# A graph-attention layer's second aggregation moved into the experts' loop, with node tiles of 125

## What was changed

Tiles become 125 nodes and super-tiles 500, so that 160 tiles and 40 super-tiles hold the nodes exactly; the edge window stays 128. Loads and stores of rows are issued as two DMAs (112 and 13 partitions). The separate stage 3 is gone: `phase_aggregate` serves layer 1 only, and `x2_table` is removed. The experts' loop prepares three super-tiles at once: for super-tile i it runs the expert steps, for i+1 layer norm and routing, for i+2 the weighted sums, and for the group behind it the scores; gathers go out earlier still. The destination logit of each edge is gathered by a second indirect DMA (8 bytes an edge) in place of transposing the selection matrix and multiplying; the scaling of the gathered rows goes from one VectorE operation per group to one ScalarE operation per tile. `h_hi` and `h_lo` get two buffers each, and the order on TensorE becomes: first matrix of step k+1, second matrix of step k, output matrix of step k-1. The unrolled body of the hardware loop has four super-tiles, where it had two.

```diff
-TILE = 128
+TN = 125
+WIN = 128
...
-    SROWS = P * SUPER
-    NSUPER = -(-N // SROWS)
-    TAIL = N - (NSUPER - 1) * SROWS
+    SROWS = TN * SUPER
+    NSUPER = N // SROWS
...
-        phase_aggregate(locals(), 2)
         phase_experts(locals())
...
+def move_rows(eng, out, in_, done):
+    for rows in (slice(0, 112), slice(112, TN)):
+        eng.dma_start(out[rows], in_[rows]).then_inc(done, 16)
...
+            def gather(s):                                   # GpSimd
+                g, b = s.group(4), s.group_ring(4)
...
+                for j in range(GROUP):
+                    pool.indirect_dma_start(gat[b][:, j, :], None, table,
+                                            bass.IndirectOffsetOnAxis(ap=sources[b][:, 0, j:j + 1], axis=0)).then_inc(gathered[b], 16)
+                    pool.indirect_dma_start(adg[b][:, j, :], None, logits_of,
+                                            bass.IndirectOffsetOnAxis(ap=sources[b][:, 1, j:j + 1], axis=0)).then_inc(gathered[b], 16)
...
+            def scale_rows(s, more, first):                  # ScalarE
+                g, b = s.group(more), s.group_ring(more)
+                act.wait_ge(ex_ready, g + 1)
+                for j in (first, first + 1):
+                    nc.scalar.activation(gat[b][:, j, 0:D], gat[b][:, j, 0:D], ACT.Copy,
+                                         scale=ex[:, j, 0:1]).then_inc(scaled, 1)
...
+            def aggregate(s, q):                             # VectorE
+                j, r = s.at(2), s.ring(4, 2)
+                t0 = SUPER * s.ring(2, 2)
...
+                for t in (2 * q, 2 * q + 1):
+                    ins = nc.vector.scalar_tensor_tensor(out=res[r][:, t, :], in0=own[:, t, 0:D], scalar=wt[:, 2, t0 + t:t0 + t + 1],
+                                                         in1=res[r][:, t, :], op0=ALU.mult, op1=ALU.add)
+                fresh.link(ins)
+                dve.wait_ge(sums_ready, 4 * j + 2 * q + 2)
+                for t in (2 * q, 2 * q + 1):
+                    ins = nc.vector.scalar_tensor_tensor(out=res[r][:, t, :], in0=quarters[0:TN, 2 + t % 2, :],
+                                                         scalar=wt[:, 1, t0 + t:t0 + t + 1],
+                                                         in1=res[r][:, t, :], op0=ALU.mult, op1=ALU.add)
+                ins.then_inc(x2_part, 1)
...
+            def slot(s):                                     # TensorE
+                ahead, later = has_super(s.at(1)), has_super(s.at(2))
+                odd = s.q % 2 == 1 and has_group(s.group(3))
+                even = s.q % 2 == 0 and has_group(s.group(2))
+                for e in range(NE):
+                    dense(0, s, e, 1, "fW1")
+                    dense(1, s, e, 0, "fW2")
+                    out(s, e)
+                    if e == 0 and even:
+                        own_sums(s)
+                    if e == 2 and ahead:
+                        turn_z(s)
+                    if e == 3:
+                        if ahead:
+                            route(s)
+                        if later:
+                            sums(s, 0)
+                    if e == 4:
+                        if ahead:
+                            add_parts(s)
+                        if later:
+                            sums(s, 1)
+                    if e == 5 and odd:
+                        turn_scores(s)
+                    if e == 6:
+                        if ahead:
+                            turn_shares(s)
+                        if odd:
+                            turn_runs(s)
+                    if e == 7 and ahead:
+                        add_bias(s)
...
+        def slots(eng, slot):
+            for i in range(-4, 4):
+                slot(Slot(i // 4, i % 4))
+            with eng.Fori(1, NSUPER // 4 - 1) as turn:
+                for q in range(4):
+                    slot(Slot(turn, q))
+            for i in range(NSUPER - 4, NSUPER + 1):
+                slot(Slot(i // 4, i % 4))
```

More of the change, by code:

```diff
@@ L542, in phase_edge_by_edge @@
         edges = T("edges", [1, E, 2], I32)
[L543 to L544 removed]
+        parts = T("parts", [TN, 2, H])
+        first = T("first", [TN, 2, H])
         src_row = T("src_row", [1, COLS])
@@ L881, in weigh @@
                 if u == 6:
-                    sums = small[:, SUM:SUM + 2 * R].rearrange("p (j s h) -> p s j h", j=GROUP, s=2)
+                    sums = small[0:TN, SUM:SUM + 2 * R].rearrange("p (j s h) -> p s j h", j=GROUP, s=2)
                     dve.wait_ge(wsum_ready, g + 1)
@@ L1018, in phase_experts @@
-        h_lo = [T(f"h{l}_lo", [P, KH, SUPER * P], F32R) for l in (1, 2)]
+        res = [T(f"res{b}", [TN, SUPER, D]) for b in range(4)]
+        own = T("own", [TN, SUPER, COLS])
+        gat = [T(f"gat{b}", [P, GROUP, COLS]) for b in range(2)]
+        adg = [T(f"adg{b}", [P, GROUP, 2]) for b in range(2)]
+        sources = [T(f"sources{b}", [P, 2, GROUP], I32) for b in range(2)]
+        ad_index = windows[:, :, 1]
+        sel = T("sel", [P, GROUP, TN])
+        sc = T("sc", [P, 2, GROUP])
@@ new lines, in phase_experts @@
+        rep = T("rep", [P, GROUP])
+        rows_t = T("rows_t", [GROUP, 2, P])
+        news = T("news", [GROUP, P + 1])
+        pen = T("pen", [GROUP, P + 1])
+        run = T("run", [GROUP, P])
+        back_t = T("back_t", [GROUP, P])
+        mx = T("mx", [P, GROUP])
+        first_edge = T("first_edge", [P, GROUP])
+        df = T("df", [P, 2, GROUP])
+        ex = T("ex", [P, GROUP, 2])
+        wt = T("wt", [TN, 3, GROUP])
+        z = T("z", [TN, SUPER, D])
+        z_hi = [T(f"z_hi{b}", [P, KD, W], F32R) for b in range(2)]
@@ new lines, in phase_experts @@
+        z_lo = [T(f"z_lo{b}", [P, KD, W], F32R) for b in range(2)]
+        stats = T("stats", [TN, SUPER, 6])
+        mv = T("mv", [TN, SUPER, 2])
+        vare = T("vare", [TN, SUPER])
+        rstd = T("rstd", [TN, SUPER])
+        logit = T("logit", [TN, SUPER, NE])
+        top1 = T("top1", [TN, SUPER])
+        tot = T("tot", [TN, SUPER])
+        share = [T(f"share{b}", [TN, SUPER, NE]) for b in range(2)]
+        share3 = T("share3", [TN, SUPER, 2 * QUAD + NE], F32R)
+        shareT = T("shareT", [2 * QUAD + NE, W], F32R)
@@ L1081, in _, with load_x, load_own @@
-            ring(sp, NSUPER, load, stores_later(store, NSUPER))
-            for b in range(2):
-                sp.wait_ge(out_stored[b], 16 * (NSUPER // 2))
+            def load_x(s, more):
+                j, b = s.at(more), s.ring(4, more)
+                if has_super(j):
+                    wait_count(sp, out_stored[b], 32 * s.turns_of(4, more))
+                    move_rows(sp, res[b], tile_view(v["x"], j * SUPER, SUPER), x_loaded[b])
+            def load_own(s, more):
+                j = s.at(more)
+                if has_super(j):
+                    wait_count(sp, x2_part, 2 * j)
+                    move_rows(sp, own, tile_view(table, j * SUPER, SUPER), own_loaded)
@@ new lines, in store @@
+            def store(s):
+                j, b = s.at(-1), s.ring(4, -1)
+                if has_super(j):
+                    sp.wait_ge(y_taken, 2 * NE * (j + 1))
+                    move_rows(sp, tile_view(v["out"], j * SUPER, SUPER), res[b], out_stored[b])
+            def slot(s):
+                store(s)
+                load_x(s, 3)
+                load_own(s, 3)
+            slots(sp, slot)
+            for b in range(4):
+                sp.wait_ge(out_stored[b], 32 * (NSUPER // 4))
@@ L1125, in _ @@
-            experts(act, ahead, step)
+                elif e == 3:
+                    act.wait_ge(logitT_p, j + 1)
+                    nc.scalar.activation(logitT, misc[0:2 * NE, 0, 0:W], ACT.Copy).then_inc(logitT_ready, 1)
+                elif e == 5:
+                    act.wait_ge(exp_in, j + 1)
+                    nc.scalar.activation(share[b][:], logit[:], ACT.Exp).then_inc(exp_ready, 1)
+                if e == 7 and s.q % 2 == 1 and has_group(s.group(3)):
+                    g = s.group(3)
+                    act.wait_ge(df_ready, g + 1)
+                    nc.scalar.activation(ex[:].rearrange("p j s -> p s j"), df[:], ACT.Exp).then_inc(df_exp, 1)
@@ L1211, in _ @@
-            experts(dve, ahead, step)
+            nc.vector.tensor_scalar(ad_index, ad_index, float(N - 1), float(PER_ROW), ALU.min, ALU.mult).then_inc(index_ready, 1)
+            dve.wait_ge(index_ready, 1)
+            nc.vector.tensor_scalar(ad_index, ad_index, float(PER_ROW - 1), None, ALU.add).then_inc(index_ready, 1)
+            prep = Chain(dve, prep_chain, 7)
+            weigh = Chain(dve, w_chain, 3)
+            fresh = Chain(dve, x2_chain, 3)
+            norm = Chain(dve, norm_chain, 2)
@@ new lines, in mix @@
+            def mix(s, e):
+                k = NE * s.at() + e - 1
+                if not has_step(k):
+                    return
+                more, e = ((-1, NE - 1) if e == 0 else (0, e - 1))
+                b, r = s.ring(2, more), s.ring(4, more)
+                for q in range(2):
```

(124 more changed lines are left out.)

729 lines of the change are left out of this document (354 added, 375 removed).

## What the kernel has to compute

```python
def gat_conv(x, src, dst, W, a_s, a_d, b, heads, ch):
    h = (x @ W).reshape(-1, heads, ch)
    al_s = jnp.einsum('nhc,hc->nh', h, a_s)
    al_d = jnp.einsum('nhc,hc->nh', h, a_d)
    e = jax.nn.leaky_relu(al_s[src] + al_d[dst], NEG_SLOPE)
    m = jax.ops.segment_max(e, dst, num_segments=N)
    ex = jnp.exp(e - m[dst])
    denom = jax.ops.segment_sum(ex, dst, num_segments=N)
    alpha = ex / denom[dst]
    out = jax.ops.segment_sum(alpha[:, :, None] * h[src], dst, num_segments=N)
    return out.reshape(-1, heads * ch) + b
...
# with a self-loop at every node:
h1 = jax.nn.relu(gat_conv(layernorm(x), src, dst, W1, ..., 4, 128))   # 512 columns
x = x + gat_conv(h1, src, dst, W2, ..., 1, 256)
...
# 8 experts on every node of z = layernorm(x), weighted by softmax(z @ Wr + br):
h = relu(bn1(z @ fW1[e] + fb1[e]))      # 256 -> 256
h = relu(bn2(h @ fW2[e] + fb2[e]))      # 256 -> 256
x = x + sum_e share[e] * (h @ Wo[e] + bo[e])
```

## The kernel as it stood

| what | value |
|---|---|
| time, median of 3 runs | 4037.3 us |
| span of the profiled execution | 4041.6 us |
| TensorE busy | 3690.1 us (91%) |
| VectorE busy | 2547.7 us (63%) |
| ScalarE busy | 2153.9 us (53%) |
| GpSimd busy | 603.5 us (15%) |
| DMA moved | 242.21 MB |

### One profiled run, no edit

One profiled execution on the slowest core, in us unless ns is written; L12 is line 12 of the kernel. 1 busy time (PEld: TensorE's weight loads), 2 busy tenths in 40 slices (PEclk: granted clock), 3 DMA queues, 4 the chain that ended last, 5 costly groups with the idle time before them and its releaser, 6 DMA issues.

```text
span 4041.6 us, 60272 instructions
## 1 busy us (share of the span) xinstructions
PE 3690.1 (91%) x20743; PEld 3168.8 (78%) x20743; DVE 2547.7 (63%) x6038; ACT 2153.9 (53%) x3545; POOL 603.5 (15%) x552
## 2 busy tenths in 40 slices
PE   7768888666759999999999999999999999999999
PEld 5657666555647888888888888888888888888888
DVE  6547777588885656565565655656555565656564
ACT  3433444100005666666666666666666666666666
POOL 3444333466630000000000000000000000000000
PEclk9989999655568999999999999999999999999999
DMA  7554554466640000000000000000000000000000
GB/s 195 173 171 127 146 153 135 137 198 205 185 148 16 11 12 22 12 22 11 22 12 11 22 12 22 11 12 22 11 22 12 22 11 12 22 11 22 12 8 11
DMA packets 195509, 242.21 MB, mean 60 GB/s; under 512 B 55916, under 2 KB 164930, under 8 KB 195274
## 3 DMA queue, kind: packets, MB, share of 16 engines
q1 hardware_dynamic: 144154, 167.28, 13.3%
q0 software_dynamic: 21120, 64.41, 5.0%
q10 hardware_dynamic: 30000, 7.07, 0.9%
HBM read 154.42 MB, written 84.29 MB: 59 GB/s over the span
## 4 chain that ended last, share of the span: by engine, by line
PE 68%; issue 1%; ACT 1%; DVE 0%; DMA 0%; POOL 0%; ACTq 0%; DVEq 0%
PE e_u L1256 43%; PE e_y L1284 22%; PE e_misc L1235 1%; PE e_misc L1229 1%; PE e_misc L1222 1%; PE e_misc L1247 0%; PE e_misc L1241 0%; ACT e_h L1113 0%; ACT e_h_hi L1113 0%; DMA e_xin<-x_table 0%; DVE e_h_lo L1188 0%; DVE e_stats L1138 0%; DVE e_z L1148 0%; DVE e_z_lo L1154 0%; ACT e_z_hi L1100 0%
## 5 line engine op out<-in xcount | busy, mean ns | idle before, releaser
L1188 DVE TENSOR_TENSOR e_h_lo<-e_h,e_h_hi 128x512 fp32r<-128x512 f32 (+1 forms) x1280 | 873.3, 682 | 1095.6 <-ACT e_h_hi L1113 1095.6
L1113 ACT ACTIVATE e_h<-e_u,bn_shift,bn_scale 128x512 f32<-128x512 f32 (+1 forms) x1280 | 986.6, 771 | 815.8 <-PE e_u L1256 815.8
L1113 ACT ACTIVATE e_h_hi<-e_u,bn_shift,bn_scale 128x512 fp32r<-128x512 f32 (+1 forms) x1280 | 975.2, 762 | 0.0
L1284 PE MATMUL e_y<-Wo_hi,e_h_hi 128*128 128x256 f32 x2512 | 702.6, 280 | 2.2 <-DVE e_h_lo L1188 2.2
L1284 PE MATMUL e_y<-Wo_lo,e_h_hi 128*128 128x256 f32 x2512 | 700.9, 279 | 0.0
L1284 PE MATMUL e_y<-Wo_hi,e_h_lo 128*128 128x256 f32 x2512 | 700.6, 279 | 0.0
L1256 PE MATMUL e_u<-e_h_hi,fW_hi 128*128 128x512 f32 (+1 forms) x1280 | 512.1, 400 | 32.8 <-issue 27.6
L1207 DVE SCALAR_TENSOR_TENSOR e_acc<-e_y,e_share,e_acc 128x256 f32<-128x256 f32 x1256 | 519.8, 476 | 2.4 <-PE e_y L1284 2.4
L1256 PE MATMUL e_u<-e_h_hi,fW_lo 128*128 128x512 f32 (+1 forms) x1280 | 500.8, 391 | 0.0
L1256 PE MATMUL e_u<-e_h_lo,fW_hi 128*128 128x512 f32 (+1 forms) x1280 | 500.0, 391 | 0.0
L1256 PE MATMUL e_u<-e_z_hi,fW_lo 128*128 128x512 f32 (+1 forms) x1280 | 500.0, 391 | 0.0
(11 more groups left out here) (163 smaller groups left out, 4466.8 us busy)
## 6 DMA issues: line engine op xcount, KB each, us to landing
h_table<-hrow POOLq DMA_DIRECT2D x40, 528.0 KB, 3.7
g_own<-h_table SPq DMA_DIRECT2D x20, 1056.0 KB, 10.1
h_table<-g_res SPq DMA_DIRECT2D x20, 1032.0 KB, 7.0
g_own<-h_table SPq DMA_DIRECT2D x20, 1032.0 KB, 9.9
x_table<-g_res SPq DMA_DIRECT2D x20, 1024.0 KB, 5.5
xin<-in_x SPq DMA_DIRECT2D x39, 512.0 KB, 3.8
e_xin<-x_table SPq DMA_DIRECT2D x39, 512.0 KB, 3.6
out<-e_acc SPq DMA_DIRECT2D x39, 512.0 KB, 2.8
```

Of the source, the lines that this page charges most:

```text
L1113: ins = nc.scalar.activation(o[:, c, 0:last_w], up[l][:, c, 0:last_w], ACT.Relu, bias=shift[l][:, e, c:c + 1], scale=scale[l][:, e, c:c + 1])
L1188: nc.vector.tensor_tensor(h_lo[l][:, c, 0:w], h[l][:, c, 0:w], h_hi[l][:, c, 0:w].bitcast(F32), ALU.subtract).then_inc(lo_ready[l], 1)
L1284: ins = nc.tensor.matmul(yp[:, j, :], hh[:, c, j * P:(j + 1) * P], ww[:, e, c, :], start=(n == 0), stop=(n == len(terms) - 1))
```

## Timing with the edit

The kernel now needs 6.2% less time.

The changed kernel takes 3790.3 us (median; 3788.0 to 3797.4), the kernel before, measured beside it, 4042.4 us: a ratio of 0.938, with a 95% interval of 0.936 to 0.940. The profiled span is 3786.3 us, 255.3 us less than before.

The account below looks back on a forecast made before the run. VectorE was taken as busiest in the second aggregation, TensorE as the experts' limit. 743 us plus 75 start-up plus 2960 for forty super-tiles of 74.0, less 4, gave about 3774, stated as 3770 us, range 3715 to 3850.

Parts of the forecast that it names:

- The sum: Whole kernel: 743 + 75 + 2960 us, less 4 us by which the profiled span exceeds the median, about 3774 us.
- The stage and the experts' start-up, 490 us, go; a start-up of about 75 us stays: Between stage 2 and experts: nearly all of 490 us removed; first gathers, scores, sums and norm, 75 us, cannot be hidden.
- The work comes back on TensorE as about 3.5 us for a super-tile of 71.5 us: Experts' loop: sums 2.4 us, weight sums 1.0 us and small transposes add about 3.5 us of TensorE time per super-tile.
- a row of 2.08 us for two tiles: Second aggregation's sums before the change, at clock 0.58; the forecast scaled them to 2.4 us for four tiles at 1.00.
- 500 columns instead of 512 save 1.0 us a super-tile: Experts' loop: matmuls of 227 ns each get fewer columns, so 192 of them save about 1.0 us per super-tile.
- VectorE and ScalarE have room: Experts' loop: VectorE gains some 8 us and ScalarE some 2 per super-tile, in gaps (42 and 46 of 71.5 us busy).
- The waits of VectorE that the upper bound allowed for: Experts' loop, milder way to end slower: VectorE waits on TensorE inside a step, a few us per super-tile.
- The strongest way to end slower, weights of 125 columns that load slowly, 590 us: Experts' loop: 7680 output matmuls wait, some 190 ns instead of 113, kernel about 4360 us; chance of slower overall 0.07.
- Stages 1 and 2 end at 743 us as before: First two stages: their end, 742.8 us before the change, enters the forecast unchanged as 743 us.

## Review

### Why the prediction was right

The forecast was 3770 us, within 3715 to 3850; it is 3790.3 us. The main cause of the gain is the one it named: **the second aggregation was a stage of its own on the path, and now runs under an expert loop that TensorE bounds.** Without that stage, and nothing put in its place, the kernel before takes 3587.7 us instead of 4044.4, so the stage was worth 456.6 us. With its work left out of the changed loop, the changed kernel takes 3642.3 us instead of 3790.3, so in the new place the same work costs 148 us. The difference between the two, some 309 us, is the gain of the move. Tiles of 125, which alone make the kernel 84 us slower (4128.7 us), take part of it back. The rest, some 28 us, goes with the loop's new body: without the aggregation's work a super-tile takes 70.4 us in the changed loop and 71.2 us in the old one with the same tiles.

That the time came within 20 us is partly luck. The sum had three terms: 743 us for the first two stages, 75 for the start-up, 2960 for the loop. In the profiled run they are 779.1, 72.5 and 2934.7 us, so that a miss of 36 us and one of 25 us the other way largely cancel.

Step by step:

- *The stage and the experts' start-up, 490 us, go; a start-up of about 75 us stays.* Right: from the end of stage 2 to the first expert ReLU it was 485.9 us and is 72.5 us. (The 490 us ended at a row at 1233.4 us that is the second matrix of the first step; the first expert matmul is at 1225.9 us, which is 8 us less.) The chain that ended last, from 780 to 862 us in the changed kernel, says what the new start-up is made of:

```profile
by line: POOL e_adg L1114 18.8%; POOL e_gat L1112 18.7%; issue 14.7%; PE e_u L1426 13.7%; PE e_misc L1510 4.5%; PE e_misc L1463 2.4%; PE e_misc L1471 2.3%; PE e_misc L1478 2.2%; PE e_misc L1452 2.0%; DVE e_z L1317 1.7%; ACT e_z_hi L1163 1.3
```

  GpSimd issues the first 32 gathers one after the other at about 1.3 us each, from 788.7 to 829.7 us: 41 of the 72.5 us, with most of the "issue" between them. Only the first 16, the gathers of the first group, have to come before the first sums. During the other 16 VectorE and TensorE work on scores, sums and layer norm, until 828.5 us. Without the aggregation's work the start-up took 33.2 us.

- *The work comes back on TensorE as about 3.5 us for a super-tile of 71.5 us.* The mechanism was right, the size somewhat high: leaving the work out makes a super-tile 2.85 us shorter (70.5 against 73.4 us). The forecast scaled a row of 2.08 us for two tiles by 0.58, the mean clock of the whole stage, to 2.4 us for four tiles; four sums took 1.92 us at a clock of 1.00. The row it scaled stood at the lower level of the clock, 0.50 (1.2 GHz), and 17 us later, at 1.00 (2.4 GHz), the same stage shows the same work in half the time, 1.03 us. The windows around the two rows, and the later row, in the kernel before (the last three columns of a window are granted clock, DMA share and GB/s):

```profile
1160.00:1168.00 8.00, 7.51 (x27) 5.79 (x26) 7.69 (x17) 0.22 (x1) 1.30 (x1) 0.50 0.47 116
1178.00:1186.00 8.00, 5.33 (x33) 3.96 (x32) 7.58 (x23) 0.22 (x1) 0.00 (x0) 1.00 0.17 58
```

```profile
1179.64 1.03 PE L954 MATMUL g_sump<-g_gat,g_sel 128*128 128x256 f32 x4
```

- *500 columns instead of 512 save 1.0 us a super-tile.* Mis-sized: 24 dense matmuls went from 5.50 to 5.44 us, which is about 0.5 us for the eight steps of a super-tile. And what was not in the sum: 24 output matmuls went from 2.75 to 2.85 us, 0.8 us for a super-tile, which is 32 us over 40 of them. With tiles of 125 in the old order it is 2.83 us, so it belongs to the tiles. Both together the tiles cost a super-tile a little (71.2 us with the tiles alone, 71.1 before) instead of sparing the loop 40 us. Two other things made up for it. The 71.5 us from which the sum started counted the short super-tile of 32 nodes as a quarter of a full one, but it took about half of one, so a full one took 71.1. And at the turns of the hardware loop TensorE waited for its own issue 8 times, 13.0 us in 1300, and with the longer body 4 times, 6.1 us. So the super-tile came out at 73.4 us where 74.0 was forecast.

- *VectorE and ScalarE have room.* Right: VectorE went from 774 to 860 us in 1300, which is about 6 us more for a super-tile where 8 were forecast, ScalarE is busy about 1 us more for a super-tile where 2 were forecast, and TensorE is busy 1294 us, 1287 before. The waits of VectorE that the upper bound allowed for did not come, and not because of the new order of the steps: with the old order put back the kernel takes 3795.9 us, which is no difference that can be told.

- *The strongest way to end slower, weights of 125 columns that load slowly, 590 us.* It did not come: the load of 125 columns takes 186 ns in the records where 128 took 188 ns, and the pace of the output matmuls rose by 4 ns (2.75 to 2.85 us for 24), not by the 77 ns of which the 590 us were made. The Trainium skill, "TensorE: Matmul & The Clock Gate", section "LDWEIGHTS (loading the stationary operand)", puts the load time in proportion to the columns, so that 125 would load slightly faster. The load's own record agrees with that in direction; the slower pace of the matmuls behind it is not explained by it.

- *Stages 1 and 2 end at 743 us as before.* This is the step that failed: they end at 779 us, 36 us later, and that is more than the whole miss of 20 us. The forecast took over the time of stage 1 because its arithmetic did not change, and did not look at what its limit was: the issuing of DMAs on SyncE, one x load and four window loads for each super-tile every 6.11 us, without waiting for another engine. Loading 125 partitions as 112 and 13 adds an issue and lengthens the pause behind it, and the turn became 7.20 us. With a single x load from the fifth super-tile on, the turn is 6.43 us and the kernel takes 3770.0 us; of the 36 us, 20 come back. The loss lies in stage 1 alone: stage 2 takes 462.8 us, and 465.0 before.

- *Why the split is there at all* shows in a run with a single x load from the first super-tile on: the turn was 6.45 us, but between 20 and 40 us the DMAs moved 85 instead of 178 GB/s, the weight loads were late, ScalarE began at 71 us, and the time stayed at 3786.9 us. A single load of 125 partitions lands 7.9 us after its issue (median, from 85 us on in the kernel with a single load from the fifth super-tile on), the pair 3.6 us. This agrees with the Trainium skill, "DMA: Bandwidth & Descriptors", section "Why a DMA increments its semaphore by 16 and not by 1", by which a DMA runs on the largest number of engines up to 16 that divides the slowest dimension of both its sides, so 5 for 125 partitions and 16 for 112. The trace agrees: its records of the semaphore that tells of a load's landing hold 16 increments for a load of 128 partitions, 5 late ones for one of 125, and 29 late ones, which is 16 + 13, for the pair of 112 and 13.

### What to carry to other kernels

A stage whose work is small on the engine that bounds the next stage is worth moving into that stage's loop. Its price there was its time on that engine, 114 us, and a longer start that nothing hides, 39 us, for a stage that cost 457; the first could be read ahead from the busy times. When a busy time is carried from one stage to another, look up the clock at the row itself and not the mean of the stage.

Before a tile size is changed for the sake of such a move, look at every stage that it touches for its own limit: stage 1 here, bound by the issuing of DMAs on SyncE, paid 20 us for 36 further DMAs of 52 KB. Exact tiles that spare padding were no gain by themselves; here they cost 84 us. No run has the move with tiles of 128, so whether the move needed the tiles is not shown.

### What the runs showed of the hardware that was not expected

- Matmuls with 125 columns of weights and 256 moving columns ran at 118 ns each (2.84 us for 24) where those with 128 columns ran at 115 ns (2.75 us), with two orders of the work. The cause was not looked for.
- A second, small DMA (13 partitions, 52 KB) on SyncE took 0.56 us more in the rows shown (0.90 for two against 0.34 for one). The turn of the queue grew by 1.09 us, twice as much: the register read behind the pair took 0.91 us on average, 0.30 us behind one load of 128 partitions.
- An x load of 125 partitions in one DMA landed 7.9 us after its issue (median); the same rows as 112 and 13 partitions landed after 3.6 us.
